# Re-planned step orders and PSUM banks, one pair of graphs loaded by halves, a second working copy, and 64-column directed scores in a four-layer graph kernel

**Profiler page.** The page is one execution under the profiler, slowest core; times in us unless marked ns, Lnnn a source line. Parts: engine busy times, 40 slices in busy tenths (PEclk is TensorE's granted clock), DMA queues, the critical chain, the costliest instruction groups (busy, mean ns, idle before and its releaser), DMA issues.

```text
span 370.5 us, 9026 instructions; the slowest of 8 cores (365.6 to 370.5 us)
## 1 busy us (share of the span) xinstructions
PE 331.3 (89%) x3440; PEld 246.6 (67%) x3440; DVE 292.1 (79%) x938; ACT 247.0 (67%) x529; POOL 247.2 (67%) x277
## 2 busy tenths in 40 slices
PE   0598999999999798789899999999999997898595
PEld 0465667666677475658788887788787775766363
DVE  1687999977998579758868656847877999999964
ACT  2565775455365687869998653674546698999951
POOL 3119855598998977988859633334488669875770
PEclk9999999999999889989999999999999999999989
DMA  6986522022031024855859620010000034276983
GB/s 180 272 218 175 186 65 64 1 65 65 23 86 44 3 58 58 152 112 89 96 107 172 129 65 2 8 36 2 0 2 0 4 58 73 60 135 80 169 177 113
DMA packets 57499, 31.53 MB, mean 85 GB/s; under 512 B 51696, under 2 KB 54000, under 8 KB 57456
## 3 DMA queue, kind: packets, MB, share of 16 engines
q1 hardware_dynamic: 55008, 21.91, 30.6%
q10 hardware_dynamic: 2448, 9.05, 8.7%
HBM read 16.79 MB, written 1.57 MB: 50 GB/s over the span
## 4 chain that ended last, share of the span: by engine, by line
PE 56%; DVE 13%; POOL 10%; ACT 8%; DMA 7%; issue 3%; SPq 2%; DVEq 0%; ACTq 0%
PE psum L966 18%; PE psum L968 17%; PE psum L967 17%; DMA eT<-e 5%; PE psum L994 4%; POOL e L548 3%; DVE w_lo L571 3%; ACT scores L934 2%; DMA x_cur<-x 2%; DVE hT_lo L571 2%; POOL rstd L486 2%; DVE stats L590 2%; POOL shift L493 2%; SPq L433 1%; POOL p_lo L542 1%
## 5 line engine op out<-in xcount | busy, mean ns | idle before, releaser
L966 PE MATMUL psum<-w_hi,hT_hi 128*128 128x384 f16 x264 | 86.7, 328 | 0.7 <-DVE w_lo L571 0.3
L967 PE MATMUL psum<-w_lo,hT_hi 128*128 128x384 f16 x264 | 86.7, 328 | 0.0
L968 PE MATMUL psum<-w_hi,hT_lo 128*128 128x384 f16 x264 | 86.5, 328 | 0.0
L966 PE MATMUL psum<-hT_hi,w_hi 128*128 128x256 f16 x288 | 80.3, 279 | 3.3 <-DVE hT_lo L571 2.7
L967 PE MATMUL psum<-hT_lo,w_hi 128*128 128x256 f16 x288 | 80.0, 278 | 0.0
L968 PE MATMUL psum<-hT_hi,w_lo 128*128 128x256 f16 x288 | 80.0, 278 | 0.0
L548 POOL TENSOR_TENSOR e<-scores,e 128x512 f16<-128x512 f32 x48 | 56.7, 1189 | 19.9 <-ACT e L823 19.4
L542 POOL TENSOR_TENSOR p_lo<-work,p_hi 128x768 f16<-128x768 f32 x24 | 39.7, 1655 | 39.4 <-ACT p_hi L823 39.1
L934 ACT ACTIVATE scores<-scores,max_h 128x128 f32<-128x128 f32 x192 | 60.0, 389 | 1.2 <-DVE abs_h L775 0.9
L620 DVE SCALAR_TENSOR_TENSOR work<-psum,row 128x768 f32<-128x768 f32 x36 | 34.1, 952 | 9.5 <-PE psum L968 6.4
L994 PE MATMUL psum<-ident,work 128*128 128x128 f32 x168 | 26.0, 292 | 17.0 <-ACT work L832 15.6
(11 more groups left out here) (120 smaller groups left out, 855.7 us busy)
## 6 DMA issues: line engine op xcount, KB each, us to landing
stage_w<-weights ACTq DMA_DIRECT2D x13, 576.0 KB, 3.8
stage_w<-weights SPq DMA_DIRECT2D x6, 576.0 KB, 7.7
x_cur<-x SPq DMA_DIRECT2D x4, 384.0 KB, 7.5
out<-work SPq DMA_DIRECT2D x8, 192.0 KB, 2.1
row<-rows SPq DMA_DIRECT2D x1, 960.0 KB, 8.7
eT<-e SPq DMA_TRANSPOSE x48, 3.4
row<-rows SPq DMA_DIRECT2D x1, 576.0 KB, 12.0
row<-rows ACTq DMA_DIRECT2D x1, 576.0 KB, 5.1
```

The source lines that it names most:

```text
L966: nc.tensor.matmul(dst, lhs[0], rhs[0], start=first, stop=False)
L967: nc.tensor.matmul(dst, lhs[0], rhs[1], start=False, stop=False)
L968: return nc.tensor.matmul(dst, lhs[1], rhs[0], start=False, stop=last)
```

**Old kernel.**

| what | value |
|---|---|
| median of 3 runs | 372.4 us (371.18 to 372.66) |
| time of the profiled execution | 372.27 us |
| its span on the slowest core, core 0 | 370.5 us |
| TensorE busy | 331.3 us, 89% |
| VectorE / ScalarE / GpSimd busy | 292.1 / 247.0 / 247.2 us |
| TensorE idle in 0 to 20 us | 12.7 us |
| TensorE idle in 20 to 100 us | 1.35 us |
| TensorE idle in 100 to 200 us | 10.5 us, granted clock 0.93 and 0.97 of full in its halves |
| TensorE idle in 200 to 300 us | 1.0 us |
| TensorE idle in 300 to 371 us | 14.2 us |

**Task.**

```python
# DiGCN layer
u = jnp.einsum('bid,bjd->bij', h, h) / temper
a = jax.nn.softmax(u, axis=-1)
delta = a * adjacency_matrix
attn = delta / (jnp.sum(delta, axis=-1, keepdims=True) + 1e-10)
hl = h @ wl.T + b_l
hs = h @ ws.T + b_s
hr = h @ wr.T + b_r
ctx = attn*upper @ hl + diag_a * hs + attn*lower @ hr        # einsums, written short
# directed layer
u_left = jnp.einsum('bih,bjh->bij', h, m_left) / temper
u_right = jnp.einsum('bih,bjh->bij', h, m_right) / temper
u = u_left * adj_tri + u_left * diag_mask + u_right * jnp.swapaxes(adj_tri, 1, 2)
```

**Patch.** All five engines get new lists of steps, and TensorE's steps new banks. Apart from the order:

- Pair 0 of step 0 is loaded, normalised, transposed, split and multiplied graph by graph (`ldx/0.0.0`, `ldx/1.0.0`, ...), and its first half is the first load.
- `hrb` (and `kb` in step 2) is written to a second place, in the buffer of the values (in that of the attention weights for `kb`), where it took `work` before. `hrb` no longer waits for `hll`, and `kb` no longer for `qw`; `hsb`, which writes `work`, now waits for `hll` where it waited for `hrl`. The columns of ones and zeros of the value buffer are now written by a step `on` in the stream.
- `hT_hi` and `hT_lo` become one buffer, ordered by graph first; the scale SH of the transposed rows moves into `rstd`.
- The directed score matmul of 128 output rows by 256 columns becomes two, of 64 rows by 192 columns each.
- For pairs 2 and 3 of step 5 the maxima (`ma`) and their negation (`sn`) are done by block of four heads.
- Code for steps done on another engine (`MOVABLE`), for DMA transposes of rows (`tt`) and for other splits is added; the new lists name none of these `tt`, `xh` and `xl` steps.

```diff
     "sync": (
-        "ldx.0.1 ldb.0.0 ldx.0.0 ldx.0.3 ldw.0.0 ldw.1.0 ldw.2.0 ldr.0.0 lda.0.0 lda.0.1 ldx.0.2 lda.0.2 ldw.3.0 ldw.4.0 "
...
+        "ldx/0.0.0 ldx.0.1 lda.0.0 ldx/1.0.0 ldw.0.0 ldw.1.0 ldw.2.0 ldx.0.3 ldx.0.2 ldr.0.0 lda.0.1 lda.0.2 ldt.0.3 "
...
     "tensor": (
-        "T.0.1@01 T.0.0@23 u.0.1@0 u.0.0@2 hl.0.1@34 hl.0.0@56 hr.0.0@34 A.0.0@2 hr.0.1@56 hs.0.0@34 T.0.2@01 A.0.1@7 "
...
+        "T/0.0.0@01 u/0.0.0@2 T.0.1@34 T/1.0.0@01 hl/0.0.0@56 u/1.0.0@2 u.0.1@0 hl/1.0.0@56 hl.0.1@34 hr.0.0@12 A.0.0@7 "
...
-        hT_hi = sb("hT_hi", [P, PAIRS, C, J, P], F16)
-        hT_lo = sb("hT_lo", [P, PAIRS, C, J, P], F16)
+        hT = sb("hT", [P, PAIRS, 2, J, C, P], F16)
...
+        def place_of(kind, s, p):
+
+            if kind in ("hrb", "hrh", "hrl"):
+                return second_work(p, True)
+            if s == 2 and kind in ("kb", "kh", "kw"):
+                return second_work(p, False)
+            return work[:, p, :, :]
...
                     wait_rows(v, s)
-                    if kind == "hrb":
-                        v.wait_ge(done["hll"], nth["hll", s, p])
-                    elif kind == "hsb":
-                        v.wait_ge(done["hrl"], nth["hrl", s, p])
-                    last = nc.vector.scalar_tensor_tensor(out=work[:, p, :, :], in0=by_graph(job, s, p), scalar=PROJ,
+                    if kind == "hsb":
+                        after(v, "hll", s, p)
+                    last = nc.vector.scalar_tensor_tensor(out=place_of(kind, s, p), in0=by_graph(job, s, p), scalar=PROJ,
                                                           in1=wide(BIASED[kind], s), op0=ALU.mult, op1=ALU.add)
...
                     for g in range(J):
                         for c in range(C):
-                            last = parts(dst[:, g * 2 * P:(g + 1) * 2 * P], (hT_hi[:, p, c, g, :], hT_lo[:, p, c, g, :]),
-                                         tuple(t[:, c, g, :] for t in ml_mr), c == 0, c == C - 1)
+                            for n, (a, b) in enumerate(((0, 0), (0, 1), (1, 0))):
+                                for cut, part in ((slice(0, P // 2), slice(0, P + P // 2)),
+                                                  (slice(P // 2, P), slice(P // 2, 2 * P))):
+                                    at_col = slice(g * 2 * P + part.start, g * 2 * P + part.stop)
+                                    last = nc.tensor.matmul(dst[cut, at_col], hT[:, p, a, g, c, cut], ml_mr[b][:, c, g, part],
+                                                            start=c == 0 and n == 0, stop=c == C - 1 and n == 2)
```

More of the change, by code:

```diff
@@ L183, in parse @@
         kind, s, p = step.split(".")
-        out.append((kind, int(s), int(p), tuple(int(b) for b in banks)))
+        kind, _, part = kind.partition("/")
+        out.append((kind, int(s), int(p), (int(part),) if part else tuple(range(J)), tuple(int(b) for b in banks)))
     return out
@@ L192 @@
 BY_GRAPH = ("sc", "ma", "sn", "ab", "ex", "eh", "el", "pv", "pr", "pf", "pn", "OT", "Oh", "Ol", "wo", "wf")
+BY_BLOCK = ("ma", "sn")
 def signal_of(kind):
@@ L197, in signal_of, with block @@
     return base if base in BY_GRAPH else kind
+MOVABLE = ("xv", "cv", "xs", "zs", "eh", "el", "hll", "hrl", "hhl", "qw", "kw", "vw", "zg", "zo", "xb")
 def number_signals():
-    count, number = {}, {}
-    for steps in STEPS.values():
-        for kind, s, p, _ in steps:
+    count, number, signals = {}, {}, {}
+    for engine, steps in STEPS.items():
+        for kind, s, p, graphs, _ in steps:
             signal = signal_of(kind)
+            if engine == "vector" and signal in MOVABLE:
+                signal += "_v"
             number[kind, s, p] = count[signal] = count.get(signal, 0) + 1
-    return number, count
-nth, TOTAL = number_signals()
+            signals[kind, s, p] = signal
+            for g in graphs:
+                number[kind, s, p, g], signals[kind, s, p, g] = count[signal], signal
+            if signal in BY_BLOCK and len(kind) == 4:
+                number[kind[:3], s, p] = count[signal]
+    return number, count, signals
+def block(base, j, c, s, p):
+    return nth[(f"{base}{j}{c}" if (f"{base}{j}{c}", s, p) in nth else f"{base}{j}", s, p)]
+nth, TOTAL, SIGNAL = number_signals()
 def readers_of(kind, s):
@@ L232, in banks_before @@
     last, before = {}, {}
-    for kind, s, p, banks in STEPS["tensor"]:
+    for kind, s, p, graphs, banks in STEPS["tensor"]:
+        if (kind, s, p) in before:
+            continue
         before[kind, s, p] = sorted({reader for b in banks for reader in last.get(b, ())})
@@ L240 @@
 BEFORE = banks_before()
-BANKS_OF = {(kind, s, p): banks for kind, s, p, banks in STEPS["tensor"]}
+BANKS_OF = {(kind, s, p): banks for kind, s, p, _, banks in STEPS["tensor"]}
+TURNED = [(s, p) for kind, s, p, _, _ in STEPS["sync"] if kind == "tt"]
 def steps_in(engine):
@@ L314, in build @@
         done = {kind: sem(f"{kind}_done") for kind in TOTAL if kind not in (
-            "ldx", "lda", "ldt", "ldw", "ldb", "ldr", "tr00", "tr01", "tr02", "tr10", "tr11", "tr12", "st0", "st1")}
-        x_loaded = [sem(f"x_loaded{p}") for p in range(PAIRS)]
+            "ldx", "lda", "ldt", "ldw", "ldb", "ldr", "tr00", "tr01", "tr02", "tr10", "tr11", "tr12", "tt", "st0", "st1")}
+        x_loaded = [[sem(f"x_loaded{p}_{g}") for g in range(J)] for p in range(PAIRS)]
         adj_loaded = [sem(f"adj_loaded{p}") for p in range(PAIRS)]
@@ L322, in build @@
         turned = [[sem(f"turned{j}{c}") for c in range(C)] for j in range(J)]
+        hT_turned = [sem(f"hT_turned{p}") for p in range(PAIRS)]
         stored = sem("stored")
@@ L361, in wait_rows, with after @@
                 eng.wait_ge(r_loaded[s % 2], 16 * (s // 2 + 1))
+        def after(eng, *step):
+            eng.wait_ge(done[SIGNAL[step]], nth[step])
         def load_weight(queue, eng, n):
@@ L373, in load_rows @@
                 for q in range(PAIRS):
-                    eng.wait_ge(done[user], nth[user, s - 2, q])
+                    after(eng, user, s - 2, q)
             n, at_row = len(ROWS[s]), ROW_AT[s % 2]
@@ L377, in load_rows, with wait_hT, wait_row_read, wait_hT_free @@
                             ).then_inc(r_loaded[s % 2], 16)
+        def wait_hT(eng, s, p, g=J - 1):
+            if (s, p) in TURNED:
+                eng.wait_ge(hT_turned[p], 16 * sum(1 for at in TURNED if at[1] == p and at[0] <= s))
+            else:
+                eng.wait_ge(done["Tl"], nth["Tl", s, p, g])
+        def wait_row_read(eng, s, p):
+            last = "xl" if (s, p) in TURNED else "T"
+            eng.wait_ge(done[last], nth[last, s, p])
+        def wait_hT_free(eng, s, p):
+            if s:
+                for kind in {0: ("u", "hl", "hr", "hs"), 1: ("u", "hl", "hr", "hs"), 2: ("q", "k", "v"),
+                             3: ("u", "ml", "mr", "hh"), 4: ("u", "ml", "mr", "hh")}[s - 1]:
+                    eng.wait_ge(done[kind], nth[kind, s - 1, p])
+        def rows_of(t, p, k, g):
+            return t[:, p, k, g.start:g.stop, :, :].rearrange("p j c i -> p j (c i)")
         def uses_before(s, p):
@@ L401, in heads, with blocks_of, second_work, values @@
             return range(R * c, R * c + R)
-        flat3 = lambda t: t.rearrange("p c j i -> p (c j i)")
+        def blocks_of(graphs):
+            return graphs if len(graphs) == 1 else tuple(range(C))
         flat2 = lambda t: t.rearrange("p j i -> p (j i)")
-        block = ctx.enter_context(nc.Block())
-        @block.sync
+        def second_work(p, of_graph):
+            if of_graph:
+                t = val[:, p, 0:2 * J * D]
+            else:
+                t = aT_all[:, p, :, :, :, :].rearrange("q k l j i -> q (k l j i)")
+            return t.bitcast(F32).rearrange("q (j d) -> q j d", j=J)
+        def values(p, k):
+            return val[:, p, :].rearrange("q (k j h e) -> q k j h e", k=2, j=J, h=H)[:, k, :, :, :]
+        def place_of(kind, s, p):
[4 more added lines that the diff above has]
+            return work[:, p, :, :]
+        engines = ctx.enter_context(nc.Block())
+        @engines.sync
         def _(sp):
             sp = Waits(sp)
-            for kind, s, p, _ in steps_in("sync"):
+            for kind, s, p, graphs, _ in steps_in("sync"):
                 digits = kind[2:]
                 if kind == "ldx":
-                    nc.sync.dma_start(x_cur[:, p, :, :].rearrange("i j d -> i (j d)"), x[p]).then_inc(x_loaded[p], 16)
+                    cut = slice(graphs[0], graphs[-1] + 1)
+                    nc.sync.dma_start(x_cur[:, p, cut, :].rearrange("i j d -> i (j d)"),
+                                      x[p][:, graphs[0] * D:(graphs[-1] + 1) * D]).then_inc(x_loaded[p][graphs[0]], 16)
                 elif kind == "lda":
@@ L439, in _ @@
             sp.wait_ge(stored, 16 * J * PAIRS)
-        @block.gpsimd
+        @engines.gpsimd
         def _(gp):
@@ L490, in _ @@
                     of_part = "xp" if kind == "xs" else "cp"
```

(123 more changed lines are left out.)

190 lines of the change are left out of this document (105 added, 85 removed), and 187 rows, old and new, of the table SCHEDULE.

**Effect.** Run time went down by 1.6%.

The changed kernel takes 366.79 us (median of 4 runs, 365.49 to 367.34) against 372.53 us for the kernel before: the ratio is 0.9836, 95% interval 0.9808 to 0.9865. That is 5.7 us faster. The profiled execution took 366.68 us, with a span of 365.0 us on its slowest core, core 7.

The account below looks back on a forecast made before the run. The prediction took TensorE to bound the kernel, busy 331.3 of 370.5 us. Its sum was 372.4 - 3.9 (scores) - 3 (start) - 3 (middle) - 2 (tail) + 1 (VectorE) = 361.5 us, range 354 to 370 us.

Parts of the forecast that it names:

- shorter directed scores: Directed score steps in a full stretch: 144 matmuls of 256 columns become pairs of 192-column halves side by side, saving 3.9 us.
- an earlier start: Start of the kernel, TensorE idle 12.7 us: half of pair 0 first and fewer bytes before the first weight, 3 us less.
- fewer waits in 100 to 200 us: Middle of the kernel: freed chains of hrb and kb and new orders remove about a third of 10.5 us idle, some 3 us.
- a shorter tail: Tail of the kernel: splitting the maxima by block brings the first exponentials earlier, 2 us of the 14.2 us idle.
- 1 us for VectorE: Cost on VectorE: the new `on` steps and split instructions were to add about 1 us.
- One of the two reasons I gave: Start of the kernel: fewer bytes stand ahead of the first weight; with half of pair 0 first, 3 us less expected.
- a pair costs 82 ns: Directed scores: if the two column halves run side by side, a pair costs 192/256 of 109 ns, 82 ns.
- with some lower-clock time: Middle, 100 to 200 us: the some 3 us removed from TensorE's idle time was to come with some lower-clock time.

**Why the prediction was right in direction and off in size.**

The prediction said 361.5 us, 10.9 us faster, by four gains: shorter directed scores 3.9 us, an earlier start 3, fewer waits in 100 to 200 us 3, a shorter tail 2, less 1 us for VectorE. Measured were 366.8 us, 5.7 us faster. The range, 354 to 370 us, holds it; the likeliest value is 5.3 us too low. That it is no further off is partly luck: the start brought more than forecast, while the scores, the middle and the tail brought less. The sizes of the middle and of the tail (3 and 2 us) were shares of idle time, without a working of which wait would go.

**The main cause of the measured gain is the start by halves.** With the first pair loaded and multiplied whole, behind the second one, and all else as in the changed kernel, the time was 372.45 us, ratio 1.002 to the kernel before: 5.7 us of gain, all of it, hang on the halves and on the first of them coming first. These two were not undone apart. TensorE's idle time in the first 20 us fell from 12.7 to 8.6 us on the slowest cores, and the first projection moved from 18.7 to 12.7 us. I had said 3 us; it was 4.1 us there, and over 5 us at the end. One of the two reasons I gave was of no use by itself: with the start whole the first weight landed as early, at 9.6 us (10.1 us with halves), yet the first projection started at 19.3 us, behind 36 score matmuls at half pace. Part of the rest is the clock: TensorE spent 8.8 us per core at the lower level against 12.4 us without the halves. Over the 192 core spans of the kernel before, a microsecond more at the lower level goes with 0.34 us more span (a straight line through them), so an estimate for 3.6 us of it is 1.2 us. The profiled executions agree: of 5.4 us between the mean spans of these two kernels 4.1 us are idle time of TensorE, which leaves 1.3 us.

**The scores bring 2.2 to 2.5 us at the mean core, where I had 3.9.** With them put back to 256 columns the kernel took 370.45 us, 3.7 us more by the medians, 2.5 us more by the mean core (the mean span of a core over all runs). The step "a pair costs 82 ns" was right: a pair costs 84 ns against 109 ns, since the two 64-row halves run side by side. The Trainium skill says so in "TensorEngine Tiling (Array Packing)", section "Tiling Modes": without row tiling, 64-column tiles make two independent ones; the trace agrees, with two 192-column matmuls in 84 ns. What I left out is the border of such a block: the next full-width matmul starts 0.18 us after the last pair (a pair's distance is 0.084), and the step ahead is 0.09 us longer. So a score step (one pair of graphs) saves 0.27 us and not 0.49, eight of them 2.2 us.

**The step that failed is the middle: "the freed chains of hrb and kb and the new orders should remove about a third of the 10.5 us".** TensorE's idle time in 100 to 200 us is 11.3 us on the slowest core, not less, and 9.5 us before and after as the mean over the eight cores. Of the forecast only the part "with some lower-clock time" came: over the same work from 82 to 190 us TensorE was idle for 0.9 us longer (10.5 and 9.6 us), but spent 2.1 us per core at the lower level of its clock where it had spent 9.0 us, and the stretch took 106.5 us where it had taken 107.9 us. One of the new waits is for a step that was to be freed. At 134.7 us a query projection waited 1.79 us for `kb`, the reader of its banks, which now writes the second working copy. `kb` stood behind a weight split of VectorE that took 4.51 us, where most take 1.35 us, as GpSimd was at work beside it. No run moved it, so what it costs at the end isn't shown.

And the new lists cost time that I had not looked for between 44 and 82 us: the changed kernel is 4.3 us ahead at 44 us and 1.6 us at 82 us. With the start whole 2.3 us are lost in the same stretch at the same waits (1.61 us for the product of the attention weights in the first layer of the third pair, 0.64 us for a transpose), so it is not the early start that fills up VectorE and GpSimd. With the same code the old lists took 366.43 us by the mean core and the new lists without the halves 368.75 us: without the early start the new order is 2.3 us the worse one. With it that is not shown: the old lists with a start by halves took 365.25 us by the mean core, 1.8 us more than the changed kernel, and a wait of 1.9 us for a bank, which only the joining of the two lists brought in, is enough to account for that. The second working copy has no gain to show either: the changed code with the old lists was 2.1 us faster than before by the mean core, what its scores save. In the new order it was not taken out alone.

The longest wait between 44 and 82 us, that of 1.61 us, was followed to its cause. At 50.7 us a mask instruction of VectorE that takes 0.3 us elsewhere took 1.74 us, as GpSimd was subtracting from 50.6 to 52.3 us. Behind it stood the low part of the attention weights, GpSimd's masks of it, and TensorE's product. With that low part moved ahead, TensorE waited 1.28 instead of 1.61 us, now for the reader of its banks, which stood behind another VectorE instruction that took 2.31 us beside GpSimd where it had taken 1.34 us. With both moved the wait went, the lead at that product grew from 2.2 to 3.8 us, but 1.0 us was lost again at the next steps and the end was no earlier (368.3 us). So this wait is one of several that stand in for each other; it is not shown to cost time at the end.

The Trainium skill, "SBUF — State Buffer", section "SBUF: two separate sides", says that GpSimd and a VectorE instruction in a two-port mode or with two SBUF inputs take one pair of ports as an exclusive lock, held for a whole instruction, so that the other blocks. The trace agrees: VectorE's mask instruction ended 0.16 us after GpSimd's.

**The tail brought less than the 2 us of the forecast.** From 300 us to the end TensorE's idle time fell from 13.7 to 11.8 us, but the changed kernel has more of its work behind it at 300 us. Over the same work, from the last directed scores (292 us) to the last output product (364 us), the lead grew by 1.1 us, and about 0.3 us of that is the shorter score step itself. In the last 60 us of the span TensorE idled for 0.6 us less (12.3 and 11.6 us) but spent 6.6 us at the lower level of its clock in place of 3.9 us. No run took the maxima by block alone, so what they did isn't shown; the wait for maxima in the whole kernel rose from 1.5 to 4.3 us. The 1 us for VectorE was of no use as a term: its busy time rose by 3.5 us (292.1 to 295.6), and what counted was where its instructions stood.

**The sum as it was:** by the mean core, 5.1 us in all would be 5.3 us (start) and 2.5 us (scores) less 2.7 us for all the rest. The 2.7 us are what is left over; near it lie the 2.3 us between new and old lists of the same code, both without the early start. These parts are from single undoings, and they need not add: in the old lists a start by halves, with 1.9 us lost to that wait for a bank, brought 1.2 us.

**What to carry to other kernels.**

Undo the parts of a large re-plan one at a time: here one small part, the first pair by halves, carried the whole measured gain, and without it the new order was 2.3 us slower than the old one. Compare two orders by the start of a step that has the same work ahead of it in both; idle time in a fixed window also changes when the work in it only shifts, as it did in the tail here. Price a narrower matmul by the distance between starts in the stream, and add the border of each block of them: 0.13 to 0.22 us of 2 us went there. When a wait is found in a full stretch, look for the second thing that the same step needs before moving the first.

**What the runs showed of the hardware that was not expected.**

- Two matmuls of 192 columns on the two halves of TensorE's output rows start as a pair every 84 ns; one of 256 columns takes 109 ns. Going in and out of such a block costs about 0.2 us together.
- At the start matmuls run at half pace: 384 columns every 0.32 us and 128 every 0.11 us, which is 1.2 GHz, and later 0.16 and 0.055 us. In the changed kernel the pace rose at 13.9 to 16.6 us, depending on the core, after first matmuls at 6.2 to 6.6 us. In the kernel before it rose at 16.3 to 18.2 us, after first matmuls at 8.5 to 9.6 us, and with the start whole at 18.3 to 21.3 us. The windows show a granted clock of 1.00 all the while, as the clock records of each trace begin only when the pace rises. In the kernel before, the first projection at 18.7 us already ran at 0.16 us, so the early projections won less than the 6 us by which they moved: nine of them cost 1.4 us more.
- A VectorE instruction of 0.3 us took 1.74 us and one of 1.34 us took 2.31 us beside a GpSimd instruction; the longest weight split of the changed kernel took 4.5 us, and TensorE waited 1.8 us behind it. The extra stands in no wait of the profile: it looks like a long instruction.
- Two cores of one execution of one kernel differed by 7.7 us (359.3 and 367.0 us) with mean granted clocks of 0.994 and 0.976. Four other cores of the same execution were granted 0.81 of the full clock for 12 to 16 us near the end.
